# One written-out stage for the second attention, its filter and its mixing

## The edit

The three stages become one, `second_attention`, with its loops written out: 48 steps `x`, one per half with a lead and a lag. In one step the engines work on half `x` of the attention, on halves a little earlier or later, and, every second step, on the filter, hidden layer and last normalization of quads some steps behind (`FILM_OUT` to `LAST` are those distances). The filter goes in pieces: for each pair of quads two pieces of 32 + 32 channels, each channel with eight tiles as columns, on all four quarters of the array, and ScalarE brings a piece back in three copies. Rings of three banks each in PSUM, one emptied by ScalarE and one by VectorE, serve all products but the scores and the mean.

The attended context stays in the chip (no `u_t`). The normalized x is made once, by ScalarE, and kept for six quads; before, VectorE made it in `attention1` and ScalarE again in `mix`. The residual's bias goes from VectorE to GpSimd. VectorE's one-column memsets are gone. The 32 best keys are told apart by one exponential of the 512 marks (0 or 1) and a product on GpSimd, where the kernel before took eight exponentials of 64 and a difference. The filter's matrices for all channels are loaded at once.

```diff
+HALVES = 2 * QUADS
+CHUNK = 2
+FRONT = (("h", 0), ("q", 0), ("q", 1)), (("q", 2), ("q", 3), ("c", 0))
+FIRST_STEP, LAST_STEP = -3, HALVES + 13
...
+FILM_OUT, FILTERED, TURNED, BACK, SECOND, LAST = 7, 8, 9, 10, 11, 12
+
+
+def filter_piece(x):
+
+    c, i = divmod(x - (2 * CHUNK + 2), 2 * CHUNK)
+    return (c, i) if i < 2 and 0 <= c < QUADS // CHUNK else None
...
+            def filter_tokens(c, i):
+                if (c, i) == (0, 0):
+                    pe.wait_ge(v.t_in, 16 * 2 * (D // v.CHANNELS))
+                pe.wait_ge(d_used, dnum("in", 2 * CHUNK * (c + 1) - 1) + 1)
+                same, other = slot("filter", c, i, 0), slot("filter", c, i, 1)
+                first = QT * (CHUNK * c % XC)
+                tiles, n = slice(first, first + CHUNK * QT), CHUNK * QT
+                for k in range(D // 4):
+                    for half, to in enumerate((same, other)):
+                        ch = half * D // 2 + i * D // 4 + k
+                        for b in range(2):
+                            r = slice(b * SEQ, b * SEQ + SEQ)
+                            w = slice((b ^ half) * SEQ, (b ^ half) * SEQ + SEQ)
+                            last = pe.matmul(to[w, k * n:k * n + n], v.tb[r, ch, :], xc[r, tiles, ch],
+                                             start=True, stop=True)
+                last.then_inc(r_ready, 2)
+
...
             def body(x):
+                piece = filter_piece(x)
+                film_in(x - 2)
+                q = quad_at(x, FILM_OUT)
+                if q is not None:
+                    film_out(q)
+                q = quad_at(x, BACK)
+                if q is not None:
+                    back(q)
+                turning = quad_at(x, TURNED)
+                if turning is not None:
+                    turn(turning)
+                front(x + 2)
+                scores(x + 1)
+                mean(x - 1)
+                if turning is not None:
+                    hidden(turning)
+                attend(x - 1)
+                if piece:
+                    filter_tokens(*piece)
...
+            def selection(x):
+
+                if not half_there(x):
+                    return
+                act.wait_ge(top_ready, x + 1)
+                r = rest[:, x % RE, :, :]
+                act.activation(r, r, ACT.Exp, scale=-2.0 ** -120, bias=far[:, 0:1]).then_inc(sel_ready, 1)
...
+            def filtered(c, i):
+                first = QT * (CHUNK * c % XC)
+                n, per = CHUNK * QT, D // 4
+                for half in range(2):
...
             def body(x):
+                piece = filter_piece(x)
+                selection(x - 1)
+                q = quad_at(x, -2)
+                if q is not None:
+                    normed_x(q)
+                turning = quad_at(x, TURNED)
+                if turning is not None:
+                    keep_turned(turning)
+                q = quad_at(x, LAST)
+                if q is not None:
+                    last_norm(q)
+                front(x + 2)
+                exps(x)
+                take(x + 1)
+                keep_mean(x - 1)
+                if turning is not None:
+                    gelus(turning)
+                keep_attended(x - 1)
+                if piece:
+                    filtered(*piece)
+                q = quad_at(x, FILTERED)
+                if q is not None:
...
+            def between(x, i):
+
+                out, back, ahead = quad_at(x, FILTERED), quad_at(x, SECOND), quad_at(x, -3)
+                if i == 0:
+                    if out is not None:
+                        out_scale(out)
+                    if back is not None:
+                        second(back)
+                if i == 1:
+                    if out is not None:
+                        out_shift(out)
+                    if back is not None:
+                        last_stats_of(back)
+                if i == 2:
+                    if back is not None:
+                        last_means(back)
+                    total_of(x - 1)
+                if i == 3:
+                    inverse(x - 1)
+                    if out is not None:
+                        first(out)
+                if i == 4:
+                    if out is not None:
+                        first_stats_of(out)
+                    if ahead is not None:
+                        stats_of(ahead)
+                if i == 5:
+                    if out is not None:
+                        first_means(out)
+                    if ahead is not None:
+                        means_of(ahead)
+                    in_scale(x - 2)
+                if i == 6:
+                    in_shift(x - 2)
...
-ATTENTION1 = [attention1, filter_tokens, mix]
+SECOND_ATTENTION = [second_attention]
```

More of the change, by code:

```diff
@@ L1276, in __init__, with add, __call__, half_there @@
         self.experts_in = m.sem("experts_in")
[L1278 to L1285, removed]
+class Order:
+    def __init__(self):
+        self.at = {}
+    def add(self, *use):
+        self.at[use] = len(self.at)
+    def __call__(self, *use):
+        return self.at[use]
+HALVES = 2 * QUADS
+CHUNK = 2
+FRONT = (("h", 0), ("q", 0), ("q", 1)), (("q", 2), ("q", 3), ("c", 0))
+FIRST_STEP, LAST_STEP = -3, HALVES + 13
+def half_there(x):
+    return 0 <= x < HALVES
+def quad_there(q):
+    return 0 <= q < QUADS
+def quad_at(x, start):
+    q = (x - start) // 2
+    return q if (x - start) % 2 == 0 and quad_there(q) else None
+FILM_OUT, FILTERED, TURNED, BACK, SECOND, LAST = 7, 8, 9, 10, 11, 12
+def filter_piece(x):
+    c, i = divmod(x - (2 * CHUNK + 2), 2 * CHUNK)
+    return (c, i) if i < 2 and 0 <= c < QUADS // CHUNK else None
+def evicted_by_scalar():
+    order = Order()
+    for x in range(FIRST_STEP, LAST_STEP):
+        odd, piece = x % 2, filter_piece(x)
+        q = quad_at(x, TURNED)
+        if q is not None:
+            order.add("turned", q)
+        if half_there(x + 2):
+            for k in FRONT[odd]:
+                order.add(*k, (x + 2) // 2)
+        if q is not None:
+            for c in range(4):
+                order.add("hidden", q, c)
+        if piece:
+            for half in range(2):
+                order.add("filter", *piece, half)
+    return order
+def read_by_vector():
+    order = Order()
+    for x in range(FIRST_STEP, LAST_STEP):
+        if half_there(x - 2):
+            order.add("in", x - 2)
+        q = quad_at(x, FILM_OUT)
+        if q is not None:
+            for i in range(2):
+                order.add("out", q, i)
+        q = quad_at(x, BACK)
+        if q is not None:
+            order.add("back", q)
+    return order
+def second_attention(nc, a, g):
     v = g.v
@@ L1339, in _, with steps_of, xc_tiles @@
+        def steps_of(body):
+            for x in range(FIRST_STEP, LAST_STEP):
+                body(x)
+        def xc_tiles(q):
+            return slice(QT * (q % XC), QT * (q % XC) + QT)
         @block.sync
         def _(sp):
[L1341 to L1359, removed]
@@ new lines, in load_experts @@
+            def load_experts():
+                with nc.allow_non_contiguous_dma(reason="small biases, turned"):
+                    for dst, src in (
+                        (v.wgu[:, :, :], a["L1_ffn_gate_up_proj"].rearrange("e h n -> h e n")),
+                        (v.wd[:, :, :], a["L1_ffn_down_proj"].rearrange("e h n -> h e n")),
+                        (v.bgu[:, :, :], a["L1_ffn_gate_up_proj_bias"].rearrange("e (i k) -> i e k", k=2)),
+                        (v.bd[:, :], a["L1_ffn_down_proj_bias"]),
+                    ):
+                        sp.dma_start(dst, src).then_inc(v.experts_in, 16)
@@ L1363, in _, with slot, dslot @@
+            load(0)
+            load(1)
+            steps_of(body)
+            sp.wait_ge(out_done, 16 * QUADS)
         @block.tensor
         def _(pe):
+            def slot(*use):
+                n = rnum(*use)
+                wait(pe, r_used, n - RB + 1)
+                return ring[n % RB]
+            def dslot(*use):
+                n = dnum(*use)
+                wait(pe, d_used, n - DB + 1)
+                return dring[n % DB]
             def front(x):
-                if x.outside():
+                if not half_there(x):
@@ L1367, in front @@
                     return
[L1368 to L1385, removed]
+                q = x // 2
@@ new lines, in front @@
+                for kind, k in FRONT[x % 2]:
+                    if kind == "h":
+                        pe.wait_ge(h_ready, q + 1)
+                    if kind == "q" and k == 0:
+                        pe.wait_ge(r_used, rnum("h", 0, q) + 1)
+                    if kind == "c":
+                        pe.wait_ge(ctx_in[q % CT], 32 * (q // CT + 1))
+                    to = slot(kind, k, q)
+                    if kind == "q":
+                        last = pe.matmul(to[0:C, :], g.m1[:, k, :], ht[:, q % 2, :], start=True, stop=True)
+                    for t in range(QT):
+                        if kind == "h":
```

(190 more changed lines are left out.)

775 lines of the change are left out of this document (260 added, 515 removed).

## The program it belongs to

```python
x = layernorm(x + first_layer(x))                  # x_text of what follows
scores = einsum('bthd,bghd->bhtg', Q, K) / sqrt(32)      # 4 heads, 64 keys
topv, topi = top_k(scores, 32); probs = softmax(topv)
attn_mean = scatter(probs, topi).mean(heads)
c_t = attn_mean @ (ctx @ Wv)
x = layernorm(x_text)
scale_in, shift_in = split(c_t @ W_film_in + b_film_in)
x = x * (1 + gate * scale_in) + gate * shift_in
y = causal_convolution(x, K) + x * D_skip          # one filter of 64 taps per channel
scale_out, shift_out = split(c_t @ W_film_out + b_film_out)
y = y * (1 + gate * scale_out) + gate * shift_out
xt = x_text + y
h = gelu(layernorm(xt) @ W1 + b1) @ W2 + b2
return layernorm(xt + h)
```

## Where the time went without the edit

| | before |
|---|---|
| time, median of 3 | 1587.65 us (1585.13 to 1589.8) |
| profiled execution's own time | 1584.99 us |
| its span | 1583.2 us |
| busy share of the span: PE / PEld / DVE / ACT / POOL | 75 / 49 / 70 / 52 / 28 % |
| mean granted TensorE clock | 0.83 |
| instructions | 28105 |

### Profiler output for the unedited kernel

How to read it: one execution, slowest core, us unless ns; L and a number is a source line. 1 busy time by engine, 2 the same in 40 slices (tenths; PEclk the granted TensorE clock), 3 DMA queues, 4 the chain that set the end, 5 groups by cost and what they waited for, 6 DMA issues and landing times. The chain is left out here.

```text
span 1583.2 us, 28105 instructions
## 1 busy us (share of the span) xinstructions
PE 1182.9 (75%) x8831; PEld 774.7 (49%) x8831; DVE 1112.0 (70%) x5293; ACT 816.7 (52%) x1675; POOL 446.8 (28%) x625
## 2 busy tenths in 40 slices
PE   1878999999985576647494777778777737599974
PEld 0456666666655232212392554545545527466653
DVE  2487666666679467989755999999999950266535
ACT  1455555555542238857553555454555524377751
POOL 0022232323222000000005444443434320167760
PEclk9999999999997798879797676675666757699997
DMA  7000000000000800000000000000000304011100
GB/s 195 17 21 13 14 25 13 25 13 25 14 14 1 106 0 0 0 0 0 1 0 10 11 17 16 11 21 11 20 12 18 80 11 82 24 39 46 47 28 11
DMA packets 69977, 40.09 MB, mean 25 GB/s; under 512 B 38666, under 2 KB 62676, under 8 KB 69844
## 3 DMA queue, kind: packets, MB, share of 16 engines
q1 hardware_dynamic: 68276, 35.32, 9.9%
q10 hardware_dynamic: 1568, 3.18, 0.6%
HBM read 26.73 MB, written 11.76 MB: 24 GB/s over the span
## 5 line engine op out<-in xcount | busy, mean ns | idle before, releaser
L1672 DVE MATCH_REPLACE8 at_rest<-at_m,at_rest 128x64 f32<-128x64 f32 x768 | 150.4, 208 | 0.0
L833 DVE TENSOR_TENSOR at_sd<-at_s,at_mk 128x512 f32<-128x512 f32 x64 | 44.1, 690 | 135.3 <-PE at_s L683 135.0
L782 POOL TENSOR_TENSOR at_pr<-at_sd,at_sm 128x512 f32<-128x512 f32 x64 | 67.0, 1047 | 190.5 <-DVE at_sm L844 190.5
L1384 PE MATMUL at_ring<-at_ht,g_m 128*96 128x512 f32 x128 | 106.8, 985 | 11.1 <-ACT at_ht L1456 11.1
L1670 DVE MAX8 at_m<-at_rest 128x8 f32<-128x64 f32 x768 | 106.2, 210 | 0.9
L1433 PE MATMUL at_f<-g_film,at_ut 97*128 97x256 f32 x128 | 63.5, 648 | 47.1 <-ACT at_ut L1495 47.1
L1398 PEld LDWEIGHTS at_s<-at_ctxt,at_qm 98*128 98x128 f32 x512 | 76.1, 230 | 33.0 <-issue 27.5
L1564 POOL TENSOR_TENSOR at_df<-at_so,at_rest 128x512 f32<-128x512 f32 x32 | 40.5, 1265 | 182.8 <-ACT at_rest L1477 182.8
L751 ACT COPY at_pts<-at_pt 128x512 f32<-128x512 f32 x64 | 37.5, 586 | 104.1 <-PE at_pt L691 104.1
L1039 PE MATMUL gate_p<-ffn_h_t,g_up_t 128*128 (+1 forms) x96 | 59.0, 765 | 36.0 <-DVE ffn_peak L1091 30.7
L1398 PE MATMUL at_s<-at_ctxt,at_qm 98*128 98x64 f32 x512 | 75.5, 311 | 12.3 <-ACT at_ctxt L1458 11.4
(11 more groups left out here) (309 smaller groups left out, 3186.1 us busy)
## 6 DMA issues: line engine op xcount, KB each, us to landing
at_ctxn<-in_ctx SPq DMA_DIRECT2D x32, 192.0 KB, 2.6
at_mk<-mask_rows SPq DMA_DIRECT2D x16, 256.0 KB, 3.6
skewed_taps<-g_taps_sb SPq DMA_DIRECT2D x1, 4096.0 KB, 32.5
mix_tb<-skewed_taps SPq DMA_DIRECT2D x16, 256.0 KB, 4.7
out<-g_x SPq DMA_DIRECT2D x16, 256.0 KB, 2.5
u_t<-at_ut ACTq DMA_DIRECT2D x16, 194.0 KB
mx_ut<-u_t SPq DMA_DIRECT2D x16, 194.0 KB
g_x<-in_x SPq DMA_DIRECT2D x2, 512.0 KB, 6.0
```

Of the source, the lines that this page charges most:

```text
L782: pool.tensor_tensor(pr[:, t % 2, :, :], sd[:, n % DEEP, :, :], sm[:, n % DEEP, :].unsqueeze(2).to_broadcast([P, 8, SEQ]), ALU.mult).then_ ...
L1384: last = pe.matmul(slot[0:C, :], g.m1[:, k - 1, :], ht[:, x.u, :], start=True, stop=True)
L1672: last = dve.match_replace(rest[:, x.par, k, :], m8[:, x.par, k, r, :], src[:, x.par, k, :], -3.0e38)
```

## Measured

The edit saved 2.6% of the run time.

| | before | after |
|---|---|---|
| time, median of 4 | 1586.39 us (1584.79 to 1589.8) | 1542.97 us (1541.36 to 1552.46) |
| ratio, 95% interval | | 0.9736 (0.9693 to 0.9779) |
| span of the profiled execution | 1583.2 us | 1541.6 us |
| busy share PE / PEld / DVE / ACT / POOL | 75 / 49 / 70 / 52 / 28 % | 79 / 54 / 69 / 53 / 30 % |
| mean granted TensorE clock | 0.83 | 0.85 |

What follows compares the result with a forecast made beforehand. PE (512 us) and VectorE (475 us), nearly level and waiting for each other, set 17.5 us per half: 560 us, plus about 55 us lag and start, 615 us for 701. Predicted 1500 us, 8 in 10 between 1430 and 1575.

Steps and rivals of the forecast that it cites:

- the part after the last half: In the merged stage, some 11 steps of lag without a half, together with the start, cost about 55 us.
- The halves: In the merged stage, each of 32 halves takes 17.5 us, 560 us, as PE and VectorE wait for each other.
- TensorE's sum: Over the merged stage, TensorE's work in attention, mixing and filter sums to 512 us, 16.0 us per half.
- the filter was put at 147 us: On TensorE in the merged stage, 4096 filter matmul instructions take 36 ns each at full clock, 147 us.
- all else was put at 365 us: TensorE's attention and mixing work, granted nearly full clock speed because it is busier, takes 216 + 149 us.
- VectorE's list: VectorE's work in the merged stage, less residual bias and half the normalization, is 475 us, 14.8 us per half.
- ScalarE was put at 11 to 12 us: ScalarE's merged-stage work, with fewer mark exponentials but more filter copies and table loads, is 11 to 12 us per half.
- The way to the other side: TensorE's clock stays at 0.66, filter instructions at 57 ns: stage 840 us, near 1725 us total; chance of slower 0.12.

## Looking back

### Why the prediction was right in its direction and too large in its size

It forecast 1500 us, 86 us less for the stage; 1543 us and 43 us came.

**Main cause of the outcome.** Laying the three stages over each other won time (how much of it came from a lighter VectorE is left open below), and the filter in pieces gave a large part of it back. From 836 us to the next stage TensorE was busy 526 of 712 us before (columns: stretch; length, busy us of PE, PEld, DVE, ACT and POOL; clock, DMA share, GB/s):

```profile
836.00:1548.00 712.00, 525.87 (x2624) 369.77 (x2624) 517.41 (x4055) 375.66 (x1034) 312.63 (x453) 0.73 0.11 28
```

and is busy 555 of 671 us after: about 71 us less idle, about 30 us more work. The work grew because the filter went from 29.3 us of matmul instructions (512, with 64 columns) to 90.0 us (4096, with 8 columns), with 10 us of holes between them, in pieces that stand in two of every four steps; all of TensorE's other work fell from 497 to 465 us, at a clock of 0.77 for 0.73. With a quarter of those matmul instructions (of 32 columns each, so as many columns in all; 23.6 us for the stage) and the piece first in its step, the kernel took 1426.6 us, against 1518.5 us with all of them in the same order: three quarters of the pieces' instructions cost 92 us, with what they do to the clock around them. The lighter selection on ScalarE is no cause: put alone into the kernel before, it took 1584.4 us for 1587.

**The step that failed: the part after the last half.** The prediction put 55 us for the start and 11 steps of lag, as if a step without a half were nearly empty. Measured are 14 us from 842 us to the first selection and 97 us after the last one, 111 us. What was left then was mostly work and not latency: the hidden layers of four quads and three filter pieces, one behind the other, with TensorE busy 72 of the 97 us. The page before had its price: 191 us for 16 quads of mixing is 12 us a quad, 48 us for four, to which the pieces and the last normalization come. With a quarter of the pieces' instructions the part after the last half still took 70 us. The 56 us too few, less 7 us that the halves came out shorter, are a miss of 49 us: the stage was put at 615 us from 842 us on and took 664. Against the time the miss is 43 us, because the forecast ended the old stages at 1543 us, and the next one began at 1548.

**The halves came out right by luck.** 32 halves were put at 17.5 us, 560 us, and took 553 us. But the first seven took 12.6 us each, since filter and mixing had not begun, and the steady ones took 18.7 us. TensorE's sum was put at 512 us and came out at 555, from two errors that went against each other: the filter was put at 147 us (36 ns an instruction) and took 90 (22 ns), and all else was put at 365 us, at a nearly full clock because TensorE would be busier, and took 465. The clock was 0.80 to 0.84 in four sets of four halves in which TensorE was busy 86 to 87%. Nor is the largest of the engines' sums the floor. In the four halves from 1092 to 1167 us TensorE leads in two (busy 19.4 of 20.8 and 19.8 of 24.5 us) and VectorE in the two others (14.3 of 14.3 and 14.7 of 15.6 us). The larger of both, added up half by half, is 68 us, where TensorE's own sum is 65; the other 7 us are waits between the engines. That an engine can't carry its slack from one step into the next, with one half of lead, is an explanation that no run tested. When the piece was put first in its step, when the fetch was put later, and when the mixing was put a step later, the waits moved to other instructions, and four halves stayed at 72 to 75 us (1518.5, 1538.1 and 1542.2 us in all).

**What held.** VectorE's list was put at 14.8 us per half and measured 58.06 / 4 = 14.5. ScalarE was put at 11 to 12 us and measured 11.6 to 12.0, table loads included. The way to the other side, 57 ns per filter instruction and the clock at 0.66, did not happen: one took 22 ns, and the clock over the stage was 0.77.

**What stays open.** What lowers the clock around the pieces was not settled. It is seen at 0.96 within a piece and at 0.50 in the 4.8 us behind it, and it rose to 0.94 in the steady part when three quarters of the pieces' instructions were left out. But leaving out work on the full array (three quarters of the hidden layer's second product) won nothing and did not raise it either (0.81, 0.76, 0.86). The cost of the overlap's order was seen only in parts: the piece first in the step won 24.5 us, of which the part after the last half has about 4. And the 43 us were not divided between the overlap and a lighter VectorE. From 836 us to the next stage VectorE's busy time fell from 517 to 473 us. Of the work that it lost, 33 us (the normalization, 17.4 us, and the one-column memsets, 15.9 us) lay in the old attention, where VectorE set the pace. No run took these from the kernel before alone.

### What to carry to other kernels

When stages are laid over each other, sum each engine per step and add the largest of each step, not the largest of the sums: work that comes in lumps is paid where it falls. Here that gave 68 us per four halves for 65, and the waits between the engines brought it to 75. Price the lag by the work that is left when the leading engine ends, at the rate of the old stage, not by the number of steps. A piece that makes a filter fit into a pipeline also cuts its columns, and eight times as many small matmul instructions on the busiest engine can eat much of what the overlap wins; a run that leaves out three quarters of them shows that price at once, with the clock's share in it.

### What the runs showed of the hardware that was not expected

Matmul instructions of 64x64 with 8 columns on four quarters ran closer together than expected: in a filter piece of the changed kernel (at 1115 us) 242 in 3.78 us, 15.6 ns each, at a clock of 0.96, and in one of the kernel that computes a quarter of the hidden layer's second product (at 1086.7 us) 256 in 7.01 us, 27.4 ns each, at 0.50. The mean of all 4096 is 22 ns. The Trainium skill, page "TensorE: Matmul & The Clock Gate", section "Wait — 56ns, not 53.3ns?", says that start-to-start never drops below about 25 ns however few the columns are. The 15.6 ns here are below that, so for instructions that go round the four quarters the measurement decides.

A full busy column stood beside the lower clock. In the 8 us around that second piece TensorE's record is busy 8.00 of 8.00 us at a granted clock of 0.50, the lower of its two levels (1.2 GHz), and the last eight output products behind it took 3.62 us, still at 0.50; at 1469.4 us of the changed kernel, at a granted clock of 1.00, the same eight took 1.89 us. The same page, section "What's actually happening", says that the throttled state is the default and that activity releases it. The trace does not show what would have released it here.

Of the changed kernel's 16 pieces 11 show a hole of 0.25 to 1.35 us marked "issue" among their 256 instructions, 10.3 us over the stage; with a quarter of the instructions there was none. The five pieces without a hole took 5.9 to 7.0 us, 23 to 27 ns an instruction; those with one took 5.3 to 7.0 us with the hole. So a hole takes back part of what the shorter spacing wins. No run here shows what it is.
